# Fourteen of nineteen filling products left out, and the steps of the schedule in another order

## The edit

Nothing but the list is changed. The steps `fill` from the sixth filling product on are taken out, so that five products remain (`fill.2 fill.2 fill.1`), and the other steps, none added or removed, stand in another order. In its end, `mnorm.3` now comes behind `oput.0`, and four of the five last `geluready` and `expready` steps stand behind everything where they stood earlier. The list's first part, the region of the fills, and its end:

```diff
-    scale.0 scalecopy.0 xstats.0 xroot.0 xnorm.0 turnx.0 lanes.0 early.0 project.0 raw.0 fill.2 fill.2
-    project.1 projectv.0 square.0 raw.1 square.1 xstats.1 table.0 xroot.1 sine.0 lengths.0 cosine.0 rotate.0
-    xnorm.1 lengths.1 root.0 turnx.1 scale.1 lanes.1 norm.0 sine.1 keep.0 acopy.0 fill.1 fill.1 T.0 early.1
-    acopy.1 project.2 copyqk.0 scalecopy.1 raw.2 square.2 root.1 xstats.2 cosine.1 rotate.1 norm.1 xroot.2
-    table.1 fill.2 q.0 qsq.0 projectv.1 T.1 copyqk.1 lengths.2 project.3 xnorm.2 cosine.2 square.3 lengths.3
-    raw.3 keep.1 scores.0 aturn.2 fill.2 fill.1 fill.3 acopy.2 kv.0 fill.4 root.2 bound.0 sine.2 sine.3
-    cosine.3 maximum.0 maximum.1 qlen.0 rotate.2 norm.2 qroot.0 project.4 exp.0 exp.1 ksq.0 vcopy.0 root.3
...
-    weights.3 probs.2 probs.3 kTcopy.0 qsq.1 ascores.0 rotate.4 rotate.5 norm.4 norm.5 qlen.1 copyprobs.2
-    copyprobs.3 keep.2 values.2 values.3 fill.1 take.2 take.3 T.4 output.1 kTcopy.1 aexp.0 T.5 ascores.1
-    ascores.2 copyqk.4 aexp.1 aexp.2 qroot.1 table.3 residual.1 shift.0 mstats.0 qunit.1 mroot.0 mnorm.0
...
-    avalues.24 avalues.25 avalues.26 avalues.27 avalues.28 turnh.2 ascores.30 copyh.2 probs.8 aexp.29 add.29
-    up.6 avalues.29 probs.9 gelu.6 copyprobs.8 up.7 gate.6 up.8 geluready.0 gelu.7 copyprobs.9 gelu.8 gate.7
-    gate.8 values.8 values.9 down.2 take.8 take.9 output.5 store.2 ascores.31 ogain.0 residual.5 shift.3
-    mstats.3 mroot.3 mnorm.3 aexp.30 aexp.31 geluready.1 geluready.2 avalues.30 avalues.31 sums.3 divide.3
-    otanh.0 turnh.3 copyh.3 up.9 gelu.9 up.10 up.11 gelu.10 gelu.11 alinear.1 gate.9 gate.10 gate.11 ystats.1
-    down.3 yroot.1 oput.0 ynorm.1 store.3 ogain.1 otanh.1 oput.1 geluready.3
+    xstats.0 xroot.0 xnorm.0 turnx.0 early.0 lanes.0 scale.0 scalecopy.0 table.0 project.0 raw.0 square.0 xstats.1
+    cosine.0 sine.0 lengths.0 project.1 square.1 xroot.1 fill.2 rotate.0 raw.1 cosine.1 fill.2 xnorm.1 lengths.1
+    root.0 norm.0 acopy.0 projectv.0 turnx.1 expready.0 lanes.1 xstats.2 sine.1 scale.1 root.1 early.1 project.2
+    rotate.1 keep.0 norm.1 fill.1 scalecopy.1 acopy.1 xroot.2 table.1 square.2 lengths.2 q.0 raw.2 T.0 copyqk.0
...
+    copyqk.2 copyqk.3 qhigh.0 scores.1 output.0 sine.4 maximum.2 square.5 raw.5 sine.5 maximum.3 qlow.0 khigh.0
+    residual.0 exp.2 klow.0 exp.3 weights.2 projectv.2 weights.3 cosine.4 qT.0 cosine.5 root.4 lengths.5 rotate.4
+    rotate.5 qTcopy.0 keep.2 kT.0 probs.2 probs.3 root.5 q.1 copyprobs.2 copyprobs.3 norm.4 values.2 kTcopy.0
+    values.3 take.2 ascores.0 take.3 output.1 norm.5 residual.1 T.4 kTcopy.1 ascores.1 shift.0 qsq.1 qlen.1 aexp.0
+    ascores.2 mstats.0 aexp.1 T.5 copyqk.4 ascores.3 aexp.2 ascores.4 copyqk.5 table.3 qroot.1 qunit.1 aexp.3
+    scores.2 mroot.0 aexp.4 mnorm.0 nroot.0 ascores.5 kvals.0 qhigh.1 qlow.1 aexp.5 turnh.0 ascores.6 copyh.0 qT.1
+    up.0 gelu.0 ascores.7 qTcopy.1 gate.0 up.1 up.2 add.1 avalues.0 gelu.1 gelu.2 table.4 add.2 maximum.4 avalues.1
+    avalues.2 aexp.6 gate.1 gate.2 down.0 ascores.8 aexp.7 ascores.9 store.0 turnx.2 add.7 maximum.5 add.3 add.4
...
+    aexp.28 ascores.29 residual.4 maximum.8 maximum.9 shift.2 avalues.24 exp.8 avalues.25 aexp.29 mstats.2 add.27
+    add.28 mroot.2 exp.9 mnorm.2 avalues.26 avalues.27 ascores.30 weights.8 turnh.2 avalues.28 avalues.29 copyh.2
+    up.6 probs.8 gelu.6 weights.9 copyprobs.8 gate.6 probs.9 copyprobs.9 up.7 up.8 gelu.7 gate.7 gelu.8 gate.8
+    values.8 values.9 take.8 down.2 take.9 store.2 output.5 ogain.0 residual.5 ascores.31 add.29 aexp.30 aexp.31
+    shift.3 avalues.30 mstats.3 mroot.3 otanh.0 avalues.31 sums.3 oput.0 mnorm.3 divide.3 turnh.3 copyh.3 up.9 up.10
+    gelu.9 gate.9 up.11 gelu.10 gate.10 alinear.1 ystats.1 gelu.11 gate.11 down.3 yroot.1 ynorm.1 store.3 otanh.1
+    ogain.1 oput.1 geluready.2 geluready.1 geluready.0 expready.1 geluready.3
```

More of the change, by code:

```diff
@@ L18 @@
-    table.1 fill.2 q.0 qsq.0 projectv.1 T.1 copyqk.1 lengths.2 project.3 xnorm.2 cosine.2 square.3 lengths.3
-    raw.3 keep.1 scores.0 aturn.2 fill.2 fill.1 fill.3 acopy.2 kv.0 fill.4 root.2 bound.0 sine.2 sine.3
-    cosine.3 maximum.0 maximum.1 qlen.0 rotate.2 norm.2 qroot.0 project.4 exp.0 exp.1 ksq.0 vcopy.0 root.3
-    weights.0 weights.1 rotate.3 qunit.0 klen.0 kroot.0 norm.3 probs.0 probs.1 raw.4 copyprobs.0 copyprobs.1
-    square.4 values.0 values.1 take.0 take.1 T.2 T.3 qhigh.0 copyqk.2 copyqk.3 project.5 square.5 qlow.0
@@ L23 @@
-    lengths.4 qT.0 kunit.0 qTcopy.0 khigh.0 raw.5 scores.1 table.2 sine.4 sine.5 lengths.5 cosine.4 maximum.2
-    klow.0 root.4 root.5 output.0 residual.0 maximum.3 cosine.5 exp.2 exp.3 kT.0 q.1 projectv.2 weights.2
-    weights.3 probs.2 probs.3 kTcopy.0 qsq.1 ascores.0 rotate.4 rotate.5 norm.4 norm.5 qlen.1 copyprobs.2
-    copyprobs.3 keep.2 values.2 values.3 fill.1 take.2 take.3 T.4 output.1 kTcopy.1 aexp.0 T.5 ascores.1
-    ascores.2 copyqk.4 aexp.1 aexp.2 qroot.1 table.3 residual.1 shift.0 mstats.0 qunit.1 mroot.0 mnorm.0
@@ L28 @@
[L28 to L47, removed]
@@ L48 @@
-    take.7 keep.5 rotate.9 lengths.10 norm.9 cosine.10 join.2 root.10 rotate.10 norm.10 sums.2 ascores.27 T.9
-    T.10 output.4 ascores.28 aexp.27 copyqk.9 copyqk.10 aexp.28 divide.2 residual.4 scores.4 shift.2 maximum.8
-    mstats.2 maximum.9 add.25 add.26 add.27 add.28 exp.8 exp.9 mroot.2 mnorm.2 weights.8 weights.9 ascores.29
-    avalues.24 avalues.25 avalues.26 avalues.27 avalues.28 turnh.2 ascores.30 copyh.2 probs.8 aexp.29 add.29
-    up.6 avalues.29 probs.9 gelu.6 copyprobs.8 up.7 gate.6 up.8 geluready.0 gelu.7 copyprobs.9 gelu.8 gate.7
@@ new lines @@
+    cosine.0 sine.0 lengths.0 project.1 square.1 xroot.1 fill.2 rotate.0 raw.1 cosine.1 fill.2 xnorm.1 lengths.1
+    root.0 norm.0 acopy.0 projectv.0 turnx.1 expready.0 lanes.1 xstats.2 sine.1 scale.1 root.1 early.1 project.2
+    rotate.1 keep.0 norm.1 fill.1 scalecopy.1 acopy.1 xroot.2 table.1 square.2 lengths.2 q.0 raw.2 T.0 copyqk.0
+    bound.0 T.1 project.3 copyqk.1 scores.0 xnorm.2 cosine.2 qsq.0 qlen.0 maximum.0 sine.2 rotate.2 root.2 square.3
+    raw.3 maximum.1 aturn.2 acopy.2 norm.2 exp.0 weights.0 projectv.1 lengths.3 exp.1 weights.1 kv.0 cosine.3 ksq.0
@@ new lines @@
+    keep.1 probs.0 sine.3 copyprobs.0 table.2 vcopy.0 project.4 probs.1 copyprobs.1 values.0 take.0 values.1 root.3
+    rotate.3 square.4 norm.3 T.2 klen.0 qroot.0 qunit.0 kroot.0 lengths.4 take.1 T.3 project.5 raw.4 kunit.0
+    copyqk.2 copyqk.3 qhigh.0 scores.1 output.0 sine.4 maximum.2 square.5 raw.5 sine.5 maximum.3 qlow.0 khigh.0
+    residual.0 exp.2 klow.0 exp.3 weights.2 projectv.2 weights.3 cosine.4 qT.0 cosine.5 root.4 lengths.5 rotate.4
+    rotate.5 qTcopy.0 keep.2 kT.0 probs.2 probs.3 root.5 q.1 copyprobs.2 copyprobs.3 norm.4 values.2 kTcopy.0
@@ new lines @@
+    avalues.3 avalues.4 avalues.5 add.5 exp.4 avalues.6 early.2 lanes.2 project.6 weights.4 aexp.8 aexp.9 ascores.10
+    ascores.11 project.7 exp.5 square.6 aexp.10 probs.4 join.0 raw.6 add.9 weights.5 probs.5 aexp.11 ascores.12
+    copyprobs.4 sine.6 ascores.13 lengths.6 root.6 cosine.6 rotate.6 avalues.7 norm.6 values.4 copyprobs.5 square.7
+    add.10 aexp.12 sums.0 values.5 ascores.14 take.4 aexp.13 T.6 ascores.15 lengths.7 raw.7 sine.7 aexp.14 project.8
+    take.5 divide.0 root.7 ascores.16 cosine.7 rotate.7 copyqk.6 output.2 aexp.15 ascores.17 square.8 rowscores.0
@@ new lines @@
+    raw.8 expready.2 lengths.8 avalues.8 avalues.9 avalues.10 avalues.11 avalues.12 aexp.16 aexp.17 cosine.8 sine.8
+    norm.7 rowmax.0 ascores.18 rowexp.0 rotate.8 residual.2 T.7 aexp.18 projectv.3 ascores.19 root.8 ascores.20
+    norm.8 shift.1 keep.3 rowweights.0 rowturn.0 add.11 table.5 aexp.19 avalues.13 add.12 rowcopy.0 rowvalues.0
+    add.13 mstats.1 avalues.14 mroot.1 rowtake.0 rowoutput.0 mnorm.1 turnh.1 copyh.1 projectv.4 rowresidual.0 up.3
+    gelu.3 add.15 join.1 add.17 up.4 T.8 ascores.21 gate.3 add.18 gelu.4 up.5 avalues.15 copyqk.7 sums.1 copyqk.8
@@ new lines @@
+    scores.3 gate.4 gelu.5 gate.5 aexp.20 down.1 ascores.22 aexp.21 ascores.23 divide.1 store.1 keep.4 turnx.3
+    aexp.22 early.3 maximum.6 maximum.7 alinear.0 lanes.3 ystats.0 ascores.24 exp.6 exp.7 project.9 project.10
+    aexp.23 add.19 add.20 add.21 weights.6 probs.6 projectv.5 yroot.0 ascores.25 raw.9 ynorm.0 weights.7 probs.7
+    avalues.16 avalues.17 avalues.18 avalues.19 sine.9 square.9 avalues.20 raw.10 avalues.21 square.10 lengths.9
+    keep.5 cosine.9 add.23 join.2 lengths.10 copyprobs.6 copyprobs.7 values.6 values.7 take.6 aexp.24 avalues.22
@@ new lines @@
+    avalues.23 sums.2 aexp.25 cosine.10 root.9 sine.10 ascores.26 root.10 take.7 rotate.9 rotate.10 norm.9 T.9
+    norm.10 ascores.27 divide.2 T.10 output.4 aexp.26 copyqk.9 add.25 add.26 copyqk.10 scores.4 aexp.27 ascores.28
+    aexp.28 ascores.29 residual.4 maximum.8 maximum.9 shift.2 avalues.24 exp.8 avalues.25 aexp.29 mstats.2 add.27
+    add.28 mroot.2 exp.9 mnorm.2 avalues.26 avalues.27 ascores.30 weights.8 turnh.2 avalues.28 avalues.29 copyh.2
```

(1 more changed line is left out.)

## The program it belongs to

```python
x = L0_attn_x                                   # (2, 1024, 128)
xn = _layernorm(x)
# s: 8 query heads over one shared key/value head, all 1024 rows of a batch seen
s = layer_norm(softmax(16 * unit(q) @ unit(k).T) @ v @ Wout) * out_norm_g
# g: two layers of local attention (window 64) and a gated MLP
for l in range(2):
    h = shift_token(y)                          # y starts as xn
    q, k, v = split(h @ wqkv[l]);  q, k = rotary(unit(q) * qs, unit(k) * ks)
    y = y + local_attention(q, k, v) @ wo[l]
    a, b = split((norm(shift_token(y)) * lg + lb) @ w1[l] + b1)
    y = y + (a * gelu(b)) @ w2[l] + b2
return x + s * silu(y)
```

## The kernel as it stood

| | us |
|---|---|
| time, median of 3 runs | 125.79 |
| span of the profiled execution (slowest core, core 1) | 123.9 |
| spans of the 8 cores | 121.1 to 123.9 |
| PE busy | 115.0 (93%) |
| ACT busy | 90.8 (73%) |
| PE busy in each ten us from 50 to 100 us | 10.0 |
| DVE busy | 87.5 (71%) |
| POOL busy | 80.3 (65%) |

### One profiled run, no edit

One profiled execution on the slowest core, in us unless ns is written; L12 is line 12 of the kernel. 1 busy time (PEld: TensorE's weight loads), 2 busy tenths in 40 slices (PEclk: granted clock), 3 DMA queues, 4 the chain that ended last, 5 costly groups with the idle time before them and its releaser, 6 DMA issues.

```text
span 123.9 us, 2938 instructions; the slowest of 8 cores (121.1 to 123.9 us)
## 1 busy us (share of the span) xinstructions
PE 115.0 (93%) x990; PEld 72.1 (58%) x990; DVE 87.5 (71%) x206; ACT 90.8 (73%) x243; POOL 80.3 (65%) x89
## 2 busy tenths in 40 slices
PE   6979999999989999999999999999999999999840
PEld 2332354675766685657367657757566866686630
DVE  1432789999898938155799896359999958235872
ACT  4033368799999998989996736698976939989501
POOL 5224885899759676997299995959999871401010
PEclk9999999999999999999999999999999999999998
DMA  2798999740000030000000003003000100000000
GB/s 66 145 263 253 226 273 305 270 109 3 0 5 0 0 87 5 0 0 0 0 5 0 0 3 87 3 3 90 0 0 0 34 14 0 0 8 0 0 20 22
DMA packets 4994, 7.12 MB, mean 57 GB/s; under 512 B 690, under 2 KB 2866, under 8 KB 4980
## 3 DMA queue, kind: packets, MB, share of 16 engines
q1 hardware_dynamic: 4980, 6.94, 21.0%
HBM read 5.37 MB, written 0.13 MB: 44 GB/s over the span
## 4 chain that ended last, share of the span: by engine, by line
PE 79%; issue 7%; ACT 7%; DVE 4%; POOLq 0%; POOL 0%; ACTq 0%; DVEq 0%
PE psS L1018 11%; PE psV L1034 11%; PE psX L1094 6%; PE psZ L1010 4%; PE psY L1121 4%; PE psX L1240 4%; PE psZ L1110 4%; PE psS L956 4%; PE psY L1161 3%; PE psZ L1172 3%; PE psY L1141 3%; PE psX L1250 3%; ACT pr L671 2%; PE psY L1147 2%; PE psX L1090 2%
## 5 line engine op out<-in xcount | busy, mean ns | idle before, releaser
L549 POOL TENSOR_TENSOR pool_sum<-pool_sum,p 128x512 f32<-128x512 f32 x16 | 20.3, 1268 | 4.5 <-ACT p L621 2.8
L621 ACT ACTIVATE p<-psS 128x512 f32<-128x512 f32 x32 | 18.2, 606 | 3.8 <-PE psS L1018 3.7
L514 POOL TENSOR_TENSOR rn<-ss,neg_half 128x8 f32<-128x8 f32 x11 | 18.9, 1725 | 1.3 <-DVE ss L849 1.3
L557 POOL TENSOR_TENSOR rot<-raw,table 128x256 f32<-128x256 f32 x22 | 15.8, 739 | 5.8 <-ACT raw L630 5.5
L1018 PE MATMUL psS<-qT,kT 128*128 128x512 f16 x64 | 17.5, 379 | 0.1
L1034 PE MATMUL psV<-p,a_values 128*64 128x256 f32 x128 | 16.1, 387 | 0.0
L671 ACT ACTIVATE pr<-psY,less 128x128 f32<-128x128 f32 x40 | 14.1, 382 | 1.4 <-DVE less L870 1.4
L1034 PEld LDWEIGHTS psV<-p,a_values 128*64 128x64 f32 x128 | 8.5, 136 | 5.5 <-issue 2.1
L630 ACT ACTIVATE raw<-psX 128x512 f32<-128x512 f32 x11 | 6.7, 608 | 5.0 <-PE psX L1092 4.6
L849 DVE TENSOR_REDUCE ss<-sq 128x8 f32<-128x512 f32 x11 | 7.5, 680 | 3.7 <-ACT sq L635 3.6
L927 DVE SCALAR_TENSOR_TENSOR gT<-psX,vec,gT 128x128 f32<-128x128 f32 (+3 forms) x11 | 4.1, 384 | 7.6 <-ACT gT L711 7.6
(11 more groups left out here) (189 smaller groups left out, 292.7 us busy)
## 6 DMA issues: line engine op xcount, KB each, us to landing
v_mix<-v_own SPq DMA_DIRECT2D x11, 128.0 KB, 2.3
wqkv_sb<-in_wqkv SPq DMA_DIRECT2D x3, 256.0 KB, 5.6
wqkv_sb<-in_wqkv SPq DMA_DIRECT2D x1, 768.0 KB, 11.8
w_sb<-in_w SPq DMA_DIRECT2D x1, 682.0 KB, 8.5
wo_sb<-in_wo SPq DMA_DIRECT2D x2, 256.0 KB, 8.2
w_sb<-in_w SPq DMA_DIRECT2D x1, 384.0 KB, 9.4
x_in<-in_x SPq DMA_DIRECT2D x2, 128.0 KB, 3.7
rope<-in_rope SPq DMA_DIRECT2D x2, 128.0 KB, 5.9
```

The lines of the kernel that those rows point to most:

```text
L514: pool.tensor_tensor(dst, src, neg_half[:, 0:src.shape[1]], ALU.pow).then_inc(roots_done, 1)
L549: pool.tensor_tensor(pool_sum[:, :], before_it, p32[:, u % RING, :], ALU.add).then_inc(a_pool_added, 1)
L557: final = pool.tensor_tensor(dst[:, :, :, a:a + hd], src[:, :, :, c:c + hd], sines[:, :, :, a:a + hd], ALU.mult)
L621: act.activation(p32[:, u % RING, :], psS[:, u % 2, :], ACT.Exp, scale=ATT_SCALE).then_inc(a_exps, 1)
```

## Forecast, written ahead of the run

TensorE was taken as full from 50 to 100 us, with VectorE and ScalarE also full from 20 to 40 us. 125.8 - 1.0 + 0.6 + 0.7 = 126.1 us, range 124.3 to 127.9 us.

## On the chip

Change in run time: +1.8%.

The changed kernel takes 127.84 us (median of 4 runs, 127.30 to 128.29) against 125.79 us before: ratio 1.0182, 95% interval 1.0114 to 1.0249, so 2.05 us slower. The profiled execution is one of 128.29 us and spans 126.5 us on its slowest core, core 5.

What follows compares the result with a forecast made beforehand.

Steps and rivals of the forecast that it cites:

- A gain of 1.0 us out of the 3.0 us of the fourteen filling products: Head, 20 to 40 us: of 3.0 us of removed fills 1.0 us is gained; the rest becomes TensorE waiting.
- remark on a lower granted clock in the head: Head: once TensorE has gaps there, a lower granted clock would add to the forecast time; no size given.
- What the new order does in the full middle I put at zero: the TensorE work there is the same: Middle, 50 to 100 us, where TensorE has no gap: the new order changes the time by zero.
- 0.6 us for a table load ahead of the last Tanh or Gelu: End: a 1.28 us table load, hidden before, now falls before the first Tanh or last block's first Gelu; costs 0.6 us.
- 0.7 us for the dummy calls behind the last Tanh: End: five dummy calls with two table changes take 3.5 us from 121.09 us, ending at 124.6 against 123.9: 0.7 us more.

## Looking back

### Why the prediction had the side right and the size wrong

**The main cause.** The change made the kernel 2.05 us slower (125.79 to 127.84 us), and the loss lies behind the start of the MLP, not where filling products were taken out: 1.2 us between the first MLP input copy and the last residual add (70.4 to 71.6 us on each of the eight cores), and 0.8 us after that add (3.34 to 4.16 us). With the old order and all nineteen fills up to that copy and the new order behind it, the kernel took 127.78 us, the whole loss. The stretch behind the third MLP copy became 0.4 us shorter, so the two ahead of it lost 0.8 us each. One of these 0.8 us is a single stall between the second and the third copy: VectorE's SBUF-to-SBUF write of the third MLP block's normalized input took 1.38 us in place of 0.31 because GpSimd's add of 1.26 us ran beside it. With that add held until the normalization was over, the write took 0.31 us, the whole middle from the first copy to the last residual add 70.8 us, and the kernel 127.36 us. In the other, between the first and the second copy, TensorE has 0.6 us more to do (29.49 us busy in place of 28.88) and idles 0.2 us; this part is not taken apart by a run. The 0.8 us at the end are two changes of ScalarE's function table for calls whose output nobody reads; with these calls moved off the end, that last part was 3.3 us again and the kernel took 127.26 us. With both mended and one more VectorE add moved, the middle was 70.7 us and the kernel took 126.23 us (125.73 for the kernel before on that chip). The 0.25 us that are then left in the middle go with 0.3 us more TensorE work in it (68.44 against 68.12 us busy); that these are the cause is not shown.

**A gain of 1.0 us out of the 3.0 us of the fourteen filling products, since VectorE and ScalarE are full from 20 to 40 us as well: it did not come.** Taking the fourteen products out of the old order alone gave 125.59 against 125.70 us (ratio 0.9977, interval 0.9946 to 1.0007): they had cost next to nothing, because they stood where TensorE waited. With nineteen products in the new order the kernel took 129.95 us, 2.1 us more than with five, so there they would not have been free; but that kernel came to its first MLP copy at 52.3 us on the slowest core, 2.2 us behind the old order, so leaving them out gave back no more than the new order, with the products placed as they were in that run, had lost. The new head with five products and the old one with nineteen are worth the same to the time (127.84 and 127.78 us). On a core that runs undisturbed the new head is faster by 1.5 us: the earliest first MLP copy moved from 47.3 to 45.8 us, in part because 0.5 us of attention scores now come behind it. But the time is that of the slowest core, and there the copy stayed at 50 to 51 us (50.1 before, 50.7 after). The two columns of a timeline that tell such cores apart are start and duration of the same projection; first the changed kernel's slowest core, core 5, then its fastest, core 6:

```profile
10.17 1.07 PE L1087 MATMUL psX<-wqkv_sb,hT 128*32 128x512 f32 x3 [1.68 <-DMA wqkv_sb<-in_wqkv]
```

```profile
8.08 0.63 PE L1087 MATMUL psX<-wqkv_sb,hT 128*32 128x512 f32 x3
```

Core 5 idled 1.68 us for the weights and then ran the products at 1.07 us for three where core 6 took 0.63; its granted clock was 0.69 from 10 to 15 us, a mean of the two levels, 1.2 and 2.4 GHz. Before, the two slowest cores also had 1.07 us there. The forecast's remark on a lower granted clock in the head came true as far as the clock goes: core 5 was granted 0.50, the level of 1.2 GHz, once more from 37.1 to 40.4 us, behind 7.00 us in which TensorE was busy 5.15 us, and core 3 from 33.8 to 37.0 us; before, all eight cores had 1.00 from 30 to 50 us.

```profile
30.00:37.00 7.00, 5.15 (x67) 3.51 (x62) 6.23 (x12) 7.00 (x25) 6.50 (x7) 1.00 0.04 9
37.10:40.40 3.30, 3.30 (x25) 2.50 (x24) 3.27 (x7) 1.73 (x6) 0.54 (x1) 0.50 0.00 0
```

What this second stretch cost core 5 is not shown; core 7 came to the copy at 50.1 us without it, core 3 with it at 47.7. When weights arrive and which level the clock is at differs from core to core and from run to run.

**"What the new order does in the full middle I put at zero: the TensorE work there is the same": the step that failed.** It is the missing 1.2 us between the first MLP copy and the last residual add. A stretch in which TensorE has no gap has one as soon as what feeds it comes late; it idled 0.85 us of the 26.64 us between the second and the third MLP copy, and 0.00 of 25.83 us before. The prediction asked only how much work there is, not which VectorE operation would lie beside which GpSimd operation. The Trainium skill, "SBUF — State Buffer", section "SBUF: two separate sides", states that VectorE and GpSimd share a pair of SBUF ports: a VectorE instruction in a two-port mode, or with two inputs in SBUF, and a GpSimd instruction exclude each other, and the one that starts first holds the pair to its end. The trace agrees that one of the two waited the other out: the write ended 0.05 us behind the add's end. It does not show the order of the rule, as the write that waited is recorded 0.07 us ahead of the add (104.99 and 105.06 us), and 0.06 us ahead on the other cores. What brought the two together is a third engine: the add is released by a ScalarE exponential, which ended at 104.99 us, just as the write began; before, that exponential started 2.1 us behind the write's start (105.21 and 103.11 us).

**"0.6 us for a table load ahead of the last Tanh or Gelu": not on the path.** The load came, at 117.46 us, and the last block's first Gelu started 3.01 us behind the normalization in place of 2.49. But the last residual add came 6.59 us behind the normalization in both kernels; VectorE reaches that add only after the attention output's normalization, which ended at 122.31 us, 0.03 us ahead of it. The Tanh itself needed no load behind an Exp (it ran at 114.23 us, the load came at 117.46 us).

**"0.7 us for the dummy calls behind the last Tanh": right.** Two loads of 1.28 us and the short calls around them were forecast to end 0.7 us behind the old end; the end is 4.16 us behind the last residual add in place of 3.34, so it was 0.82 us, and with the calls moved away it was 3.3 us again. The Trainium skill, "ScalarE: Activation LUTs", section "What ACT_TABLE_LOAD costs", gives 1283 ns for a load and about as much again for a drain. The load is 1.28 us in the trace; of a drain nothing is seen, as the next call starts 0.01 us behind the load's end.

**The sum.** Forecast +0.3 us = -1.0 + 0.0 + 0.6 + 0.7; measured about nothing in the head by the medians (2.05 less 1.2 and 0.8; 0.6 us between the slowest cores of the two profiled executions), +1.2 in the middle, nothing for the Gelu's load, +0.8 at the end. The forecast was 1.7 us too low: a gain of 1.0 us that did not come, a zero that was 1.2 us and 0.1 us at the end, less a cost of 0.6 us that did not come either. Only the last term was sized well. That the side came out right is owed to that term; of the other three none held, and two of the errors partly cancelled.

### What to carry to other kernels

When a static order moves, look at the VectorE operations from SBUF to SBUF on the critical path, and at what releases the long GpSimd operation nearest to each: one meeting cost 0.8 us here, as much as four filling products. A call that does nothing still costs if it ends the program: two dummy calls with a table change each made ScalarE the last engine by 0.8 us. And of cores that run the same list, judge the head by the slowest: 1.5 us won on an undisturbed core was not seen in the time. A mark between two stretches should also be checked for work that crossed it, as two attention score steps did here.

### What the runs showed of the hardware that was not expected

- A stall that is lifted can move: with GpSimd's add held back by one wait, the add itself grew from 1.26 to 1.80 us and a VectorE product of 0.69 us to 1.43 us, and still the kernel was 0.48 us faster in its median.
- On the kernel before's core 1, three projection products took 1.07 us at 9.03 us and 0.73 us at 13.56 us, although the profile grants it 1.00 from 5 to 15 us; the durations say more of a core's head than its granted clock.
- The same kernel's eight cores agree within 0.06 us over 70 us once the weights are in, and differ by 2.8 us (before) and 4.9 us (the changed kernel) in when they reach the first MLP copy.
